# C rows of a state-space scan: spread by matmuls and copies, or stored to device memory and spread by one broadcasting transfer per pair

## The chip, the cores and the metric

One Trainium2 chip, eight cores, one program on all of them. Core c works for batch row c // 4 and for one tile of 128 positions of that row; it gets the positions up to the end of its tile, shifted to the end of 512 rows. The metric is the device time of the slowest core in microseconds (us).

## What is computed

A decoder of two layers, each of mixer, cross attention and expert network, with a residual addition after every part. The change is in the first part, a selective state-space mixer:

```python
ssm_in = x_conv @ W_xproj.T
dt_raw = ssm_in[..., :1]
B_ssm = ssm_in[..., 1:1 + d_state]
C_ssm = ssm_in[..., 1 + d_state:]
delta = jax.nn.softplus(dt_raw @ W_dt.T + b_dt)
A = -jnp.exp(A_log)
deltaA = jnp.exp(delta[..., None] * A)
deltaB_u = delta[..., None] * B_ssm[:, :, None, :] * x_conv[..., None]

def step(h, inp):
    dA, dBu, c = inp
    h = dA * h + dBu
    y = jnp.einsum('bds,bs->bd', h, c)
    return (h, y)
...
y = ys.transpose(1, 0, 2) + x_conv * D
y = y * jax.nn.silu(z)
return y @ W_out.T
```

There are 16 states (d_state), 256 inner channels and up to 512 positions.

## The kernel before, in words

Channels lie on partitions (two halves, DH), positions along the free axis. The 512 positions are worked in two halves b of S = 256, and the 16 states in 8 pairs, so the scan takes 16 pairs p: p = 0 to 7 in the first half, 8 to 15 in the second, whose scans begin from the last column of the first half's states.

One pair takes these steps, each on its own engine and all in the order in which the code is written; an engine never takes a later instruction first:

- TensorE spreads the pair's two B rows to all partitions (rows_b): a matmul with one column of the selection matrix pickb, broadcast, as weights, over parts, which holds the 32 rows of B and C in three bf16 pieces, so that their sum is the fp32 value. It does the same with the two C rows (rows_c, bank 1).
- ScalarE computes the decay exp(delta·A) into PSUM for both states (decay, L1128) and copies the spread C rows from PSUM to cbc (rows_c, L1136), which has two buffers.
- VectorE forms dbu = du · B (enter, L697, one pair ahead) and scans (scan, L711), four instructions a pair. In the second half a scan overwrites the state that the first half's pair left in hst, so it waits until that product has been read.
- GpSimd multiplies both states by their C rows (weigh, L485), hc = hst · cbc. It waits for the states, for c_ready, and for the gather of two pairs before.
- TensorE adds the products into a PSUM bank by matmuls with the identity (gather).

TensorE's order in step p of the loop is: a unit of a later stage's preparation (soft_unit, for some p), rows_b(p+2), rows_c(p+1), extras, gather(p−1). Among the extras is project(0) at p = 10, ahead of gather(9): the output projection of the first half. Its sum is added to the residual x_res by VectorE (mixed(0), L728) at the end of p = 10, ahead of the work on pair 12's dbu and of the scans of pair 11. GpSimd does part of a later stage's preparation between the pairs, such as the low pieces of the keys (low_keys, L441) after pair 3.

The last pair's product is made by VectorE (L766) so that it does not wait for GpSimd.

SyncE issues all transfers from one queue (SP in the rows). Before: the two halves of x, the packs first, inner, mixer, a flag tile and the two masks, then xatt, soft, moe0, linatt and moe1, all at the start without a wait. Then it waits for the low key pieces (xk_low) and issues 32 small transfers that place key pieces into slots (kz and kz_last, two for each of 8 slots and both heads of a pair), and later, as the queries' pieces come, 16 transfers of q_slots; the keys' and queries' slots are first read by the attention after the scan. At the end it stores the output.

```python
for slot, (_, k) in enumerate(SLOTS):
    for j in range(2):
        ...
        sp.dma_start(kz[at:at + HD, j], kparts[rows, k, 0:P]).then_inc(s["xk_slots"], 16)
        sp.dma_start(kz_last[at:at + HD, :, j, :], kparts[rows, k, P:KPAD]).then_inc(s["xk_slots"], 16)
```

Of the kernel before, what the change touches and what calls it, by code (L numbers as in the profile page):

```python
# [82 lines left out]
B_BANK = (0, 6)  # L83
C_BANK = 1
DA_BANK = (2, 3)
# [69 lines left out]
def build(nc, x_d, valid_d, mask_d, maskr_d, pack_d, out_d):  # L155

    with ExitStack() as ctx:
        def sb(name, shape, dt=F32):
            return ctx.enter_context(nc.sbuf_tensor(name, shape, dt))
# [45 lines left out]
        hst = sb("hst", [P, NS, DH, S])  # L205
        cbc = sb("cbc", [P, 2, 2, S])
        hc = sb("hc", [P, 2, 2, DH, S])
# [3 lines left out]
        def room(buffer, at, *shape):  # L211
# [67 lines left out]
            ssm_psum dt_psum part_hi parts_ready relu_ready exp_ready soft_ready small_ready lr_ready du_ready delta_ready  # L279
            b_psum c_psum da_ready c_ready dbu_ready h_ready hc_ready first_hc_ready last_hc_ready y_added  # L280
            yg_ready mix_out keep_ready
# [54 lines left out]
        def normalise(n, eng, ops):  # L336
# [10 lines left out]
                              ALU.mult).then_inc(s["weights_ready%d" % (n >= POOL_WEIGHTS)], 1)  # L347

        def weighed(eng, n):

            if n in SHARED_UNITS:
                eng.wait_ge(s["share_weighed"], SHARED_UNITS.index(n) + 1)
            else:
                eng.wait_ge(s["weighed"], 4 * (VECTOR_UNITS.index(n) + 1))
# [11 lines left out]
        @block.sync  # L366
        def _(sp):

            xv = x_d.rearrange("(t p) d -> p t d", p=P)
            for b in range(NB):  # L370
                sp.dma_start(x_res[:, b * TT:(b + 1) * TT, :], xv[:, b * TT:(b + 1) * TT, :]).then_inc(s["ld_x%d" % b], 16)
            for pk in ("first", "inner", "mixer", "xatt", "soft", "moe0", "linatt", "moe1"):
                sp.dma_start(w[pk]["all"][:, :], pack_d[pk]).then_inc(s["ld_" + pk], 16)
                if pk == "mixer":
                    sp.dma_start(valid[:, :], valid_d).then_inc(s["ld_valid"], 16)
                    sp.dma_start(mask_i[:, 0, :, :], mask_d).then_inc(s["ld_mask"], 16)
                    sp.dma_start(mask_i[:, 1, :, :], maskr_d).then_inc(s["ld_mask"], 16)


            sp.wait_ge(s["xk_low"], 1)  # L380
            sp.wait_ge(s["kz_zeroed"], 2)
            for slot, (_, k) in enumerate(SLOTS):
                for j in range(2):
                    at = SLOT * slot + HD * j
                    rows = slice(DK * j, DK * (j + 1))
                    sp.dma_start(kz[at:at + HD, j], kparts[rows, k, 0:P]).then_inc(s["xk_slots"], 16)
                    sp.dma_start(kz_last[at:at + HD, :, j, :], kparts[rows, k, P:KPAD]).then_inc(s["xk_slots"], 16)
            for b in range(NB):
                for slot, (q, _) in enumerate(SLOTS):
                    sp.wait_ge(s[("xq_high", "xq_middle", "xq_low")[q]], b + 1)  # L390
                    sp.dma_start(q_slots[SLOT * slot:SLOT * (slot + 1), b],
                                 qparts[:, b, q, :]).then_inc(s["xq_slots%d" % b], 16)

            sp.wait_ge(s["res"], at_res(5, 1))
            sp.dma_start(out_d, x_res[:, OWN, :]).then_inc(s["stored"], 16)
            sp.wait_ge(s["stored"], 16)

        @block.gpsimd
        def _(pool):
# [71 lines left out]
            def weigh(p):  # L471

                pool.wait_ge(s["h_ready"], 2 * p + 2)
                pool.wait_ge(s["c_ready"], p + 1)
                if p >= 2:
                    pool.wait_ge(s["y_added"], p - 1)
                i = p % PAIRS
                if p + 2 == NB * PAIRS:

                    for k in range(2):  # L480
                        nc.gpsimd.tensor_tensor(hc[:, p % 2, k], hst[:, 2 * i + k],
                                                cbc[:, p % 2, k:k + 1, :].to_broadcast([P, DH, S]),
                                                ALU.mult).then_inc(s["first_hc_ready" if k == 0 else "hc_ready"], 1)
                    return
                nc.gpsimd.tensor_tensor(hc[:, p % 2], hst[:, 2 * i:2 * i + 2],  # L485
                                        cbc[:, p % 2].rearrange("p k (o t) -> p k o t", o=1)
                                        .to_broadcast([P, 2, DH, S]), ALU.mult).then_inc(s["hc_ready"], 1)
# [58 lines left out]
        def _(dve):  # L546
# [71 lines left out]
            def less_high(b):  # L618
                dve.wait_ge(s["part_hi"], b + 1)
                v.tensor_tensor(rest[0:96, b, :], ps[0:96, BC_BANK[b], 0:S], parts[0:96, b, :],  # L620
                                ALU.subtract).then_inc(s["rest_ready"], 1)
# [140 lines left out]
            dve.wait_ge(s["h_ready"], 2 * NB * PAIRS)  # L762
            dve.wait_ge(s["c_ready"], NB * PAIRS)
            dve.wait_ge(s["y_added"], NB * PAIRS - 2)
            for k in range(2):
                v.tensor_tensor(hc[:, 1, k], hst[:, NS - 2 + k], cbc[:, 1, k:k + 1, :].to_broadcast([P, DH, S]),  # L766
                                ALU.mult).then_inc(s["last_hc_ready"], 1)
# [249 lines left out]
        def _(act):  # L1017
# [27 lines left out]
            def high_part(b):  # L1045
                act.wait_ge(s["ssm_psum"], b + 1)
                a.copy(parts[0:96, b, :], ps[0:96, BC_BANK[b], 0:S]).then_inc(s["part_hi"], 1)

            def step_abs(b):
                act.wait_ge(s["dt_psum"], b + 1)  # L1050
# [35 lines left out]
            step_exp(0)  # L1086
            step_square(0)
            step_relu(0)
            step_log(0)
# [41 lines left out]

            def rows_c(p):
                act.wait_ge(s["c_psum"], p + 1)
                if p >= 2:
                    act.wait_ge(s["hc_ready"], p - 1)
                a.copy(cbc[:, p % 2].rearrange("p k t -> p (k t)"), ps[:, C_BANK, :]).then_inc(s["c_ready"], 1)  # L1136

            def soft_unit(u):
# [22 lines left out]
            for p in range(NB * PAIRS):  # L1161
# [3 lines left out]
                decay(p, 1)  # L1165
                rows_c(p)
                if p == 0:
                    high_part(1)
                    whole_keys()
                if p == 1:  # L1170
# [158 lines left out]
        def _(pe):  # L1329
# [71 lines left out]

            def rows_c(p):
                if p >= 1:
                    pe.wait_ge(s["c_ready"], p)
                spread(C_BANK, p, NS, "c_psum")

            tap_rows(0)
# [9 lines left out]
            rows_b(0)  # L1417
            rows_c(0)
            pe.wait_ge(s["taps_added"], NB)
# [85 lines left out]
            for p in range(NB * PAIRS):  # L1505
# [5 lines left out]
                if p + 2 < NB * PAIRS:  # L1511
                    rows_b(p + 2)
                if p + 1 < NB * PAIRS:
                    rows_c(p + 1)
                if p == 0:
# [17 lines left out]
            def scores(b, g):  # L1533

                if g == 0:
                    pe.wait_ge(s["xk_slots"], 16 * 4 * len(SLOTS))
                    pe.wait_ge(s["xq_slots%d" % b], 16 * len(SLOTS))
                    if b == 0:

                        pe.wait_ge(s["dbu_ready"], NB * PAIRS)  # L1540
                        pe.wait_ge(s["c_ready"], NB * PAIRS)
                        pe.wait_ge(s["h_ready"], 2 * NB * PAIRS)
# [427 lines left out]
```

## Time and profile before

| what | value |
|---|---|
| time, median of 3 runs | 207.4 us (205.93 to 207.78) |
| the profiled execution | 208.59 us |
| its span on the slowest core (core 4) | 206.6 us |
| spans of the other cores | 199.7 to 205.1 us |
| busy on core 4: TensorE, VectorE, ScalarE, GpSimd | 170.0, 145.5, 102.8, 74.4 us |
| mean granted TensorE clock, core 4 | 0.917 of full |

The span goes from the first to the last instruction of one core; the time of the profiled execution has 2 us around it. All rows are of core 4 and count from the start of its span. PE is TensorE's matmuls, PEld its weight loads, DVE VectorE, ACT ScalarE, POOL GpSimd, SPq the queue of SyncE. A row of a timeline gives start, duration, engine, line, operation, what is written from what, the count that was merged, and in brackets the idle time of the engine before it with what ended it.

### The profile page before, as it was taken

The page shows a single profiled execution, that of the slowest core. Times are in us where ns is not written, and L with a number is a line of the kernel's source. Part 1 is how long each engine was busy: PE and PEld are TensorE (multiplying, and loading weights), DVE is VectorE, ACT ScalarE, POOL GpSimd, SP SyncE. Part 2 cuts the span into 40 slices and gives each one's busy share as a digit, 9 for nine tenths or more (in the row PEclk, how much of TensorE's full clock was granted, in tenths as well). Part 3 has the DMA queues.
Part 4 walks back from the last instruction along what each step waited for, and adds up shares of the span by engine and source line. Part 5 has one row for each costly group of instructions (what it writes and reads, how often), then busy time and mean ns, then how long its engine had stood idle before and what let it go on. Part 6 is the DMA issues. An engine that isn't in the chain of part 4 may idle for free.

```text
span 206.6 us, 2753 instructions; the slowest of 8 cores (199.7 to 206.6 us)
## 1 busy us (share of the span) xinstructions
PE 170.0 (82%) x895; PEld 105.0 (51%) x898; DVE 145.5 (70%) x327; ACT 102.8 (50%) x253; POOL 74.4 (36%) x71
## 2 busy tenths in 40 slices
PE   7787753987587859999498996996999999995993
PEld 2366531433253435654145742552657976844941
DVE  6658999999999999995964399769510061259335
ACT  2159985846686378893340672056264401047200
POOL 2144065474477567762620168034110000116010
PEclk9889699699999996999969999999579999578799
DMA  6899910000000000120002100000000000000000
GB/s 89 228 359 314 328 79 3 2 0 16 16 16 16 0 0 3 27 52 25 0 3 75 26 2 0 3 2 0 0 0 3 0 3 0 0 0 0 3 0 13
DMA packets 6893, 8.81 MB, mean 43 GB/s; under 512 B 2912, under 2 KB 5728, under 8 KB 6624
## 3 DMA queue, kind: packets, MB, share of 16 engines
q1 hardware_dynamic: 6880, 8.65, 14.6%
q8 instruction: 7, 0.11, 0.2%
q14 instruction: 6, 0.05, 0.1%
HBM read 7.20 MB, written 0.07 MB: 35 GB/s over the span
## 4 chain that ended last, share of the span: by engine, by line
PE 40%; DVE 32%; issue 12%; ACT 8%; DMA 3%; POOL 1%; SPq 1%; POOLq 0%; DVEq 0%; ACTq 0%
PE ps L1331 38%; DVE hst L711 13%; ACT ps L1128 3%; DMA w_inner<-pack_inner 3%; DVE xn L572 2%; DVE dbu L697 1%; PE ps L1339 1%; ACT att L1234 1%; DVE parts L626 1%; DVE relu_u L841 1%; DVE nmx L977 1%; DVE hc L935 1%; DVE nmx L981 1%; POOL rstd L408 1%; DVE oT L869 1%
## 5 line engine op out<-in xcount | busy, mean ns | idle before, releaser
L485 POOL TENSOR_TENSOR hc<-hst,cbc 128x1024 f32<-128x1024 f32 x14 | 33.0, 2358 | 31.3 <-DVE hst L711 31.3
L1331 PE MATMUL ps<-hc,w_first 128*128 128x512 f32 x64 | 33.1, 644 | 4.2 <-POOL hc L485 4.2
L1128 ACT ACTIVATE ps<-delta,acol 128x256 f32<-128x256 f32 x64 | 27.4, 467 | 13.1 <-DVE hst L711 13.0
L408 POOL TENSOR_TENSOR rstd<-veps,mhalf 128x2 f32<-128x2 f32 x10 | 7.4, 736 | 60.4 <-DVE veps L567 58.6
L711 DVE TENSOR_TENSOR_SCAN hst<-ps,hst,dbu 128x256 f32<-128x256 f32 x32 | 21.4, 729 | 0.5 <-issue 0.4
L697 DVE TENSOR_TENSOR dbu<-du,ps 128x1024 f32<-128x1024 f32 x16 | 19.5, 1218 | 1.3
L1331 PE MATMUL ps<-parts,pickb 96*128 96x256 bf16 x64 | 11.6, 286 | 10.2 <-ACT cbc L1136 10.2
L711 DVE TENSOR_TENSOR_SCAN hst<-ps,dbu 128x256 f32<-128x256 f32 x32 | 19.8, 670 | 0.0
L1331 PEld LDWEIGHTS ps<-hc,w_first 128*128 128x128 f32 x64 | 11.6, 196 | 15.7 <-issue 8.9
L1331 PEld LDWEIGHTS ps<-parts,pickb 96*128 96x128 bf16 x64 | 5.8, 104 | 17.3 <-ACT cbc L1136 12.7
L363 POOL TENSOR_TENSOR att<-att,keep 128x512 f32<-128x512 f32 x6 | 8.1, 1344 | 12.7 <-ACT att L1234 12.5
L1331 PE MATMUL ps<-w_moe,xnT 128*128 128x512 f32 (+1 forms) x28 | 11.4, 519 | 0.0
L1331 PE MATMUL ps<-k,w_soft 64*128 64x154 f32 x64 | 10.9, 334 | 0.0
L363 DVE TENSOR_TENSOR att<-att,keep 128x512 f32<-128x512 f32 (+1 forms) x12 | 9.8, 845 | 0.9 <-ACT att L1234 0.7
L1234 ACT ACTIVATE att<-ps 128x512 f32<-128x512 f32 (+1 forms) x18 | 8.2, 525 | 4.2 <-PE ps L1331 4.2
L572 DVE TENSOR_SCALAR xn<-x_res,mv,rstd 128x128 f32<-128x128 f32 x16 | 7.2, 485 | 4.1 <-POOL rstd L408 4.1
L1331 PE MATMUL ps<-parts 128*128 128x512 bf16 x25 | 8.8, 490 | 1.6 <-DVE parts L580 1.2
L1331 PEld LDWEIGHTS ps<-k,w_soft 64*128 64x128 f32 x64 | 9.6, 212 | 0.7 <-issue 0.5
L1136 ACT COPY cbc<-ps 128x512 f32<-128x512 f32 x16 | 9.2, 575 | 0.0
L1339 PE MATMUL ps<-w_first,xn 128*128 128x128 f32 x18 | 4.2, 306 | 5.9 <-DVE xn L572 5.9
L1023 ACT COPY xnT<-ps 128x256 f32<-128x256 f32 x8 | 3.0, 372 | 10.9 <-PE ps L1339 10.9
L1331 PE MATMUL ps<-xc_both,w_mixer 128*128 128x256 f32 (+1 forms) x16 | 5.3, 488 | 3.1 <-ACT zs L1042 2.5
(216 smaller groups left out, 347.5 us busy)
## 6 DMA issues: line engine op xcount, KB each, us to landing
w_soft<-pack_soft SPq DMA_DIRECT2D x1, 2060.0 KB, 17.6
w_xatt<-pack_xatt SPq DMA_DIRECT2D x1, 1041.0 KB, 10.6
q_slots<-qparts SPq DMA_DIRECT2D x16, 64.0 KB, 2.6
w_linatt<-pack_linatt SPq DMA_DIRECT2D x1, 897.0 KB, 20.1
w_moe<-pack_moe SPq DMA_DIRECT2D x1, 588.0 KB, 18.5
w_moe<-pack_moe SPq DMA_DIRECT2D x1, 580.0 KB, 20.9
w_mixer<-pack_mixer SPq DMA_DIRECT2D x1, 520.0 KB, 7.8
w_inner<-pack_inner SPq DMA_DIRECT2D x1, 512.0 KB, 5.7
```

What stands on the lines that cost most here:

```text
L363: ops.tensor_tensor(part, part, keep[:, i // 2, b:b + 1, :].to_broadcast([P, heads, S]), ALU.mult).then_inc(s["xm_ready%d" % (i == 1)], 1)
L408: nc.gpsimd.tensor_tensor(rstd[:, b, :], veps[:, b, :], mhalf[:, :], ALU.pow).then_inc(s["rstd_ready"], 1)
L485: nc.gpsimd.tensor_tensor(hc[:, p % 2], hst[:, 2 * i:2 * i + 2], cbc[:, p % 2].rearrange("p k (o t) -> p k o t", o=1) .to_broadcast([P, 2, ...
L572: ins = v.tensor_scalar(xn[:, b, t, :], x_res[:, b * TT + t, :], mv[:, b, t, 0:1], rstd[:, b, t:t + 1], ALU.subtract, ALU.mult)
L697: v.tensor_tensor(dbu[:, p % 2], du[:, b].rearrange("p (o a) t -> p o a t", o=1) .to_broadcast([P, 2, DH, S]), ps[:, B_BANK[p % 2], :].rea ...
L711: ins = v.tensor_tensor_scan(hst[:, n, dh, :], ps[:, DA_BANK[k], half_cols(dh)], dbu[:, p % 2, k, dh, :], first, ALU.mult, ALU.add)
L1023: a.copy(xt(b), ps[:, NORM_BANK[layer, b], 0:S]).then_inc(s["xt_ready"], 1)
L1128: ins = a.activation(ps[:, DA_BANK[k], half_cols(dh)], delta[:, b, dh, :], ACT.Exp, scale=acol[:, dh, n:n + 1])
L1136: a.copy(cbc[:, p % 2].rearrange("p k t -> p (k t)"), ps[:, C_BANK, :]).then_inc(s["c_ready"], 1)
L1234: a.activation(weights[(b * G + g) % 3][:, 2 * i:2 * i + n, :].rearrange("p j t -> p (j t)"), ps[:, SCORE_BANK[i], 0:n * S], ACT.Silu, sca ...
L1331: return nc.tensor.matmul(out, lhsT, rhs, start=start, stop=stop, **kw)
L1339: ins = nc.tensor.transpose(ps[:, NORM_BANK[layer, b], tile_cols(i)], xn[:, b, t, :], ident)
```

## The change

C is no longer spread by TensorE and copied by ScalarE. ScalarE copies the 32 rows of B and C of a half in fp32 from PSUM to a small tile c_rows (rows_copied, once for each half: after the square of the step size, and in step p = 0 after high_part(1)). SyncE stores them to a tensor in device memory, c_dram, and for each pair issues one transfer that reads the pair's two rows (2 KB) for all 128 partitions and writes 256 KB into cbc, which now has three buffers with a semaphore each. From pair 3 on, such a spread waits until the product of three pairs before has been made, since it overwrites its buffer. GpSimd and, for the last pair, VectorE wait for the buffer's semaphore. VectorE's less_high(1) also waits for the copy of the second half's rows.

The transfers stand in SyncE's one queue, in this order: x, first, inner, mixer with flags and masks, xatt; the store of the first half's rows; the spreads of pairs 0 to 2; the packs soft, moe0, linatt and moe1, each followed by one spread (pairs 3 to 6); the store of the second half's rows; the spread of pair 7; the wait for xk_low and the 32 slot transfers; the spreads of pairs 8 to 15; q_slots.

```diff
-            for pk in ("first", "inner", "mixer", "xatt", "soft", "moe0", "linatt", "moe1"):
+            def load(pk):
                 sp.dma_start(w[pk]["all"][:, :], pack_d[pk]).then_inc(s["ld_" + pk], 16)
+            for pk in ("first", "inner", "mixer", "xatt"):
+                load(pk)
...
+            def store_rows(b):
+                sp.wait_ge(s["rows_copied"], b + 1)
+                sp.dma_start(c_dram[b], c_rows[:, b, :]).then_inc(s["rows_stored"], 16)
+            def spread_c(p):
+                b, i = divmod(p, PAIRS)
+                if i == 0:
+                    sp.wait_ge(s["rows_stored"], 16 * (b + 1))
+                if p >= C_BUFS:
+                    sp.wait_ge(s["hc_ready"], p - C_BUFS + 1)
+                sp.dma_start(cbc[:, p % C_BUFS].rearrange("p k t -> p (k t)"),
+                             c_dram[b, NS + 2 * i:NS + 2 * i + 2].rearrange("(o k) t -> o (k t)", o=1)
+                             .to_broadcast([P, 2 * S])).then_inc(s["c_ready%d" % (p % C_BUFS)], 16)
+            store_rows(0)
+            for p in range(C_BUFS):
+                spread_c(p)
+            for n, pk in enumerate(("soft", "moe0", "linatt", "moe1")):
+                load(pk)
+                spread_c(C_BUFS + n)
+            store_rows(1)
+            spread_c(C_BUFS + 4)
             sp.wait_ge(s["xk_low"], 1)
...
+            for p in range(C_BUFS + 5, NB * PAIRS):
+                spread_c(p)
...
+        def c_landed(eng, p):
+            eng.wait_ge(s["c_ready%d" % (p % C_BUFS)], 16 * (p // C_BUFS + 1))
...
-                pool.wait_ge(s["c_ready"], p + 1)
+                c_landed(pool, p)
...
+                if b:
+                    dve.wait_ge(s["rows_copied"], b + 1)
...
+            def rows_copied(b):
+                act.wait_ge(s["ssm_psum"], b + 1)
+                if b == 0:
+                    act.wait_ge(s["rest_ready"], 1)
+                a.copy(c_rows[:, b, :], ps[0:32, BC_BANK[b], 0:S]).then_inc(s["rows_copied"], 1)
...
-            def rows_c(p):
-                act.wait_ge(s["c_psum"], p + 1)
-                if p >= 2:
-                    act.wait_ge(s["hc_ready"], p - 1)
-                a.copy(cbc[:, p % 2].rearrange("p k t -> p (k t)"), ps[:, C_BANK, :]).then_inc(s["c_ready"], 1)
...
-                if p + 1 < NB * PAIRS:
-                    rows_c(p + 1)
```

SyncE's queue before, from the xatt pack on (the slot transfers go on in this manner, 32 in all):

```order
L373 DMA w_xatt<-pack_xatt 128x2082
L373 DMA w_soft<-pack_soft 128x4120
L373 DMA w_moe<-pack_moe 128x1176
L373 DMA w_linatt<-pack_linatt 128x1794
L373 DMA w_moe<-pack_moe 128x1160
L386 DMA kz<-kparts 8x8x128
L387 DMA kz_last<-kparts 8x8x32
```

The same queue now, from the soft pack to the first slots (c_dram holds the rows, cbc is the tile that GpSimd reads):

```order
L380 DMA w_soft<-pack_soft 128x4120
L402 DMA cbc<-c_dram 128x512
L380 DMA w_moe<-pack_moe 128x1176
L402 DMA cbc<-c_dram 128x512
L380 DMA w_linatt<-pack_linatt 128x1794
L402 DMA cbc<-c_dram 128x512
L380 DMA w_moe<-pack_moe 128x1160
L402 DMA cbc<-c_dram 128x512
L393 DMA c_dram<-c_rows 32x256
L402 DMA cbc<-c_dram 128x512
L420 DMA kz<-kparts 8x8x128
L421 DMA kz_last<-kparts 8x8x32
```

Four packs have moved behind the first store and spreads, and a spread stands behind each of them; the slots come after pair 7's spread. The end of the slots in the queue now:

```order
L420 DMA kz<-kparts 8x8x128
L421 DMA kz_last<-kparts 8x8x32
L402 DMA cbc<-c_dram 128x512 x8
L427 DMA q_slots<-qparts 16x8x256 x16
L431 DMA out<-x_res 128x128
```

The eight spreads of the second half stand behind the last slot. TensorE before, around the projection of the first half (parts,pickb are B and C rows, hc,w_first is a gather, the one ahead of w_mixer,yg that of pair 8, w_mixer,yg the projection):

```order
L1331 MATMUL ps<-parts,pickb 128x256 x4
L1331 MATMUL ps<-xc_both,skip 128x256 x2
L1331 MATMUL ps<-hc,w_first 128x512 x2
L1331 MATMUL ps<-parts,pickb 128x256 x4
L1331 MATMUL ps<-w_mixer,yg 128x128 x4
L1331 MATMUL ps<-hc,w_first 128x512 x2
```

And the same place now:

```order
L1372 MATMUL ps<-parts,pickb 128x256 x2
L1372 MATMUL ps<-xc_both,skip 128x256 x2
L1372 MATMUL ps<-hc,w_first 128x512 x2
L1372 MATMUL ps<-parts,pickb 128x256 x2
L1372 MATMUL ps<-w_mixer,yg 128x128 x4
L1372 MATMUL ps<-hc,w_first 128x512 x2
```

Two of four row matmuls are gone from each group; the projection stands behind the gather of pair 8 as before.

## Rows read from the trace of the kernel before

**Rows 1.** Busy time by stretch: length, PE, PEld, DVE, ACT, POOL, clock, DMA, GB/s.
```profile
25.00:60.00 35.00, 24.62 (x86) 11.91 (x86) 34.02 (x51) 23.99 (x57) 19.67 (x11) 0.94 0.09 27
60.00:72.00 12.00, 10.15 (x45) 5.72 (x44) 11.79 (x17) 6.90 (x17) 8.13 (x4) 1.00 0.06 9
72.00:90.00 18.00, 15.45 (x64) 8.99 (x63) 17.14 (x27) 14.95 (x38) 12.06 (x9) 0.91 0.06 14
35.00:40.00 5.00, 4.29 (x10) 1.72 (x11) 4.90 (x8) 4.62 (x12) 3.40 (x2) 0.66 0.01 2
```

**Rows 2.** The page's chain that ended last, share of the span by engine.
```profile
PE 40%; DVE 32%; issue 12%; ACT 8%; DMA 3%; POOL 1%; SPq 1%; POOLq 0%; DVEq 0%; ACTq 0%
```

**Rows 3.** The page's costliest groups: busy us and mean ns, then idle before.
```profile
L1331 PE MATMUL ps<-parts,pickb 96*128 96x256 bf16 x64 | 11.6, 286 | 10.2 <-ACT cbc L1136 10.2
L1136 ACT COPY cbc<-ps 128x512 f32<-128x512 f32 x16 | 9.2, 575 | 0.0
```

**Rows 4.** Timeline of SyncE's queue: issues of packs, mask, first and last slot.
```profile
2.26 0.43 SPq L373 DMA_DIRECT2D w_inner<-pack_inner  x1
...
3.68 0.68 SPq L376 DMA_DIRECT2D mask_i<-mask  x1
...
5.83 0.45 SPq L373 DMA_DIRECT2D w_soft<-pack_soft  x1
...
45.18 0.79 SPq L386 DMA_DIRECT2D kz<-kparts  x1
...
65.49 0.61 SPq L387 DMA_DIRECT2D kz_last<-kparts  x1
```

**Rows 5.** Timeline of ScalarE, first step sizes and B, C rows.
```profile
15.62 0.36 ACT L1047 CAST parts<-ps 96x256 bf16<-96x256 f32 x1
...
16.55 0.72 ACT L1062 ACTIVATE du<-expu,sq_shift 128x512 f32<-128x512 f32 x1
```

**Rows 6.** Timeline of GpSimd: products of pairs 0, 4, 8 and 13.
```profile
27.86 2.36 POOL L485 TENSOR_TENSOR hc<-hst,cbc 128x1024 f32<-128x1024 f32 x1 [10.09 <-DVE hst L711]
...
47.21 2.36 POOL L485 TENSOR_TENSOR hc<-hst,cbc 128x1024 f32<-128x1024 f32 x1 [0.83 <-DVE hst L711]
...
64.21 2.36 POOL L485 TENSOR_TENSOR hc<-hst,cbc 128x1024 f32<-128x1024 f32 x1 [1.54 <-DVE hst L711]
...
85.20 2.36 POOL L485 TENSOR_TENSOR hc<-hst,cbc 128x1024 f32<-128x1024 f32 x1 [1.55 <-DVE hst L711]
```

**Rows 7.** Transfers: count, KB each, median us from issue to landing.
```profile
x_res<-x SPq DMA_DIRECT2D x2, 128.0 KB, 2.5
mask_i<-mask SPq DMA_DIRECT2D x1, 256.0 KB, 7.6
...
out<-x_res SPq DMA_DIRECT2D x1, 64.0 KB, 1.6
```

**Rows 8.** Timeline of VectorE: the residual addition of the first half.
```profile
72.25 0.39 DVE L728 TENSOR_TENSOR x_res<-ps,x_res 128x256 f32<-128x256 f32 x1
```

**Rows 9.** Timeline of TensorE: gathers, B and C rows, projection.
```profile
35.09 0.39 PE L1331 MATMUL ps<-parts,pickb 96*128 96x256 bf16 x2 [2.61 <-ACT cbc L1136]
36.10 3.68 PE L1331 MATMUL ps<-hc,w_first 128*128 128x512 f32 x4 [0.62 <-POOL hc L485]
39.58 0.64 PE L1331 MATMUL ps<-parts,pickb 96*128 96x256 bf16 x4
...
66.70 1.90 PE L1331 MATMUL ps<-hc,w_first 128*128 128x512 f32 x4
68.44 0.38 PE L1331 MATMUL ps<-parts,pickb 96*128 96x256 bf16 x2
...
69.75 1.06 PE L1331 MATMUL ps<-w_mixer,yg 128*128 128x128 f32 x8
...
87.91 1.88 PE L1331 MATMUL ps<-hc,w_first 128*128 128x512 f32 x4
```

**Rows 10.** Timeline of all engines: TensorE's first matmul on w_inner.
```profile
8.05 0.70 PE L1331 MATMUL ps<-xnT,w_inner 128*128 128x259 f32 x2 [0.83 <-DMA w_inner<-pack_inner]
```

More of the change, by code:

```diff
@@ L83 @@
 B_BANK = (0, 6)
-C_BANK = 1
+C_BUFS = 3
 DA_BANK = (2, 3)
@@ L205, in build @@
         hst = sb("hst", [P, NS, DH, S])
-        cbc = sb("cbc", [P, 2, 2, S])
+        cbc = sb("cbc", [P, C_BUFS, 2, S])
+        c_rows = sb("c_rows", [32, NB, S])
+        c_dram = nc.dram_tensor("c_dram", (NB, 32, S), F32).ap()
         hc = sb("hc", [P, 2, 2, DH, S])
@@ L279, in build @@
             ssm_psum dt_psum part_hi parts_ready relu_ready exp_ready soft_ready small_ready lr_ready du_ready delta_ready
-            b_psum c_psum da_ready c_ready dbu_ready h_ready hc_ready first_hc_ready last_hc_ready y_added
+            b_psum rows_copied rows_stored da_ready c_ready0 c_ready1 c_ready2 dbu_ready h_ready hc_ready first_hc_ready last_hc_ready y_added
             yg_ready mix_out keep_ready
@@ L481, in weigh @@
                         nc.gpsimd.tensor_tensor(hc[:, p % 2, k], hst[:, 2 * i + k],
-                                                cbc[:, p % 2, k:k + 1, :].to_broadcast([P, DH, S]),
+                                                cbc[:, p % C_BUFS, k:k + 1, :].to_broadcast([P, DH, S]),
                                                 ALU.mult).then_inc(s["first_hc_ready" if k == 0 else "hc_ready"], 1)
@@ L485, in weigh @@
                 nc.gpsimd.tensor_tensor(hc[:, p % 2], hst[:, 2 * i:2 * i + 2],
-                                        cbc[:, p % 2].rearrange("p k (o t) -> p k o t", o=1)
+                                        cbc[:, p % C_BUFS].rearrange("p k (o t) -> p k o t", o=1)
                                         .to_broadcast([P, 2, DH, S]), ALU.mult).then_inc(s["hc_ready"], 1)
@@ L762, in _ @@
             dve.wait_ge(s["h_ready"], 2 * NB * PAIRS)
-            dve.wait_ge(s["c_ready"], NB * PAIRS)
+            last = (NB * PAIRS - 1) % C_BUFS
+            c_landed(dve, NB * PAIRS - 1)
             dve.wait_ge(s["y_added"], NB * PAIRS - 2)
             for k in range(2):
-                v.tensor_tensor(hc[:, 1, k], hst[:, NS - 2 + k], cbc[:, 1, k:k + 1, :].to_broadcast([P, DH, S]),
+                v.tensor_tensor(hc[:, 1, k], hst[:, NS - 2 + k], cbc[:, last, k:k + 1, :].to_broadcast([P, DH, S]),
                                 ALU.mult).then_inc(s["last_hc_ready"], 1)
@@ L1087, in _ @@
             step_square(0)
+            rows_copied(0)
             step_relu(0)
@@ L1165, in _ @@
                 decay(p, 1)
-                rows_c(p)
                 if p == 0:
                     high_part(1)
+                    rows_copied(1)
                     whole_keys()
@@ L1400, in rows_b @@
                 spread(B_BANK[p % 2], p, 0, "b_psum")
[L1402 to L1405, printed above, removed]
             tap_rows(0)
@@ L1417, in _ @@
             rows_b(0)
-            rows_c(0)
             pe.wait_ge(s["taps_added"], NB)
@@ L1540, in scores @@
                         pe.wait_ge(s["dbu_ready"], NB * PAIRS)
-                        pe.wait_ge(s["c_ready"], NB * PAIRS)
                         pe.wait_ge(s["h_ready"], 2 * NB * PAIRS)
```

## The prediction, blind

> **What bounds the kernel now.** I read first the busy time by stretch. The change acts in the scan of the mixer, from 22 to 95 us, and there the reader is to see one full engine: VectorE works 34.02 of 35 us between 25 and 60, 11.79 of the next 12 and 17.14 of the next 18 [rows 1]. ScalarE, GpSimd and TensorE have room in the same stretches. So a pair of states lasts as long as VectorE's own work on it, and what takes work from TensorE and ScalarE shortens nothing by itself. The chain that ended last gives ScalarE 8% and "issue" 12% [rows 2], but its steps within the scan are the last semaphore ahead of a VectorE instruction that had hardly an idle moment; the stretch decides, not the chain.
>
> Second, what is removed: 64 row-spreading matmuls of 286 ns, half of them for C, and 16 copies of 575 ns on ScalarE [rows 3], 32 × 0.286 = 9.2 us and 16 × 0.575 = 9.2 us of engines that don't set the pace.
>
> Third, since C will come from SyncE's queue (SP), the rows of that queue. It is one line: what stands behind a waiting or a slow issue waits too. In the kernel before it holds 32 issues for kz and kz_last, the first at 45.18 us, the last from 65.49 to 66.10, about 0.6 us each [rows 4]: 20.9 us in which SP does nothing else, which nobody feels, since the slots are read only after the scan.
>
> **The change part by part.** Pairs are numbered 0 to 15; pair 8 opens the second half.
>
> *C rows of pairs 0 to 7.* The first copy of the rows (96 partitions take 0.36 us; I take that for 32 as well) fits on ScalarE behind the square that ends at 17.27 [rows 5]. The store and three spreads then have until pair 0's product starts at 27.86 [rows 6]. One issue costs 0.43 to 0.68 us [rows 4], landing takes 1.6 us for 64 KB to device memory and 2.5 us for 128 KB in a quiet queue [rows 7]: copied at 17.7, stored at about 20, spread by 24. In time, even if ScalarE's 0.4 us shifts what follows. Spreads 3 to 7 wait for the products of pairs 0 to 4 and are issued at about 30, 36, 40, 45 and 50, each two pairs or more ahead of its reader. The packs in between are far ahead of their readers too. Cost nothing; the cover is those two pairs.
>
> *C rows of pair 8.* Its spread stands behind all 32 issues of kz. These now start behind the spread of pair 7, which waits until pair 4's product has ended, 47.21 + 2.36 = 49.57 [rows 6]. One issue of a 256 KB tile, 0.68 as for the mask [rows 4], and the slots begin at 50.2 in place of 45.18. With the same 20.9 us they end at 71.1, and only then is the spread of pair 8 issued. Landing, counted from the issue's start: no row shows a 256 KB transfer in a quiet queue. From below 1.6 us (64 KB), from above 7.6 us (the 256 KB mask with the weights in flight) [rows 7]. I take 3.0, nearest to the 2.5 of x_res, plus 128 KB more. So C lands at 74.1, and pair 8's product, which started at 64.21, starts at 74.2.
>
> The Trainium skill (DMA: Bandwidth & Descriptors, section "Anatomy of one DMA — SWDGE (gpsimd) path") fits a transfer issued from GpSimd with 2.0 us plus its bytes at 436 GB/s; no run here shows that path, and by it the landing would be an estimated 2.6 us and the sum 0.4 us smaller.
>
> *Who waits.* GpSimd waits in its own order, and TensorE waits in the gather of pair 8. Behind that gather in TensorE's order stands the projection of the first half, and for its sum VectorE waits with the residual addition, at 72.25 in the kernel before [rows 8]. VectorE's queue is in order, so the scans of pairs 11 to 15 wait with it. How late may pair 8 be? Product 2.36 us, 0.13 to the gather (66.57 to 66.70), 1.74 to the next matmul, 0.38 for B rows, 1.06 for the projection [rows 6, 9]: 5.7 us, so a start after 66.5 is felt one for one. 74.2 is 7.7 too late.
>
> On top comes TensorE's clock. It will have had nothing to do since 66. In the kernel before it idled 2.61 us up to 35.09; the next gather took 3.48 us to the next matmul in place of 1.74 [rows 9], with the granted clock at 0.66 of full on average over those 5 us [rows 1], so part of it at the lower level, 1.2 GHz. I take that gather time here: +1.7. Then 74.2 + 2.36 + 0.1 + 3.48 + 0.38 + 1.06 = 81.6 in place of 72.25: **VectorE stands 9.4 us.** Lower bound with 1.6 us of landing and a full clock: 72.7 + 5.7 = 78.4, or 6.1 us. Upper bound with 7.6 us and the projection at the lower clock too: 78.7 + 8.8 = 87.5, or 15 us.
>
> Afterwards VectorE goes on at its old pace: TensorE's gathers of pairs 9 and 10 are made up before VectorE needs the B rows of pair 13, since TensorE needs some 3 us there and VectorE works 5 us first. Nothing downstream had been waiting for something else, so the whole rest of the kernel moves.
>
> *What is gained.* On TensorE the gather of pair 13 stood behind C rows until 87.91, though its product had ended at 85.20 + 2.36 = 87.56 [rows 6, 9]; from there the order runs to the end of the scan without a long gap: 0.3 us. If VectorE's idle time in the three stretches all went, 2.0 us [rows 1]; I take 0.3, as its gaps have no C in them. The later packs leave the start to w_inner, for which TensorE waited 0.83 us [rows 10]; that pack is issued at 2.26, 3.6 us ahead of the first of them [rows 4], so I take 0 of these 0.83.
>
> *What is exposed.* C rows filled gaps on TensorE. Without them the gap ahead of the gather of pair 5 grows to about 2.7 us, as long as the one that let the clock fall at 35. B rows are two pairs ahead there: 0, at most the 1.7 us of one slow gather.
>
> Sum: 9.4 − 0.3 = 9.1 us. Against the profiled execution, 208.6, that makes 217.7; the median of the runs shown, 207.4, lies 1.2 lower and gives **216.5 us**.
>
> **The rivals.**
>
> *Landing is slow.* 128 partitions read the same 2 KB, while nothing else is in flight; by the mask's 7.6 us the stall grows to 14 or 15 us: 207.4 + 14 = 221. For it: no such read is in the trace. Against it: the mask's time was mostly a queue.
>
> *Landing is quick and the clock holds.* 6.1 − 0.3: 213.2. Against it: an idle time four times the one that let the clock fall.
>
> *The relief is real.* If ScalarE's copies and the matmuls were what VectorE waited for, the three stretches lose their 2.0 us: 207.4 + 9.4 − 2.0 = 214.8. Against it: hardly any of VectorE's gaps is put down to either.
>
> *No stall, on the other side.* The 0.6 us per issue is a pace that SP kept because nothing stood behind, and 32 issues go by faster. It decides at a spread that lands by 66.5: issue by 63.5, so 32 issues in 13.3 us, 0.42 us each. The cheapest issues in the trace, of whole packs, take 0.43 [rows 4], and the slots kept 20.9 / 32 = 0.65 us each with a DMA share of 0.06 to 0.09 [rows 1, 4]. If it came, pair 8 would be in time and only the gain stays: 207.1, or 205.4 with all of VectorE's gaps gone.
>
> The Trainium skill bears on this rival (DMA: Bandwidth & Descriptors, section "Issuing engines are not separate DMA queues"): issuing from several engines saves only the sequencer's time, which it calls usually small beside the transfer. Read as a rule, 32 issues on one queue would hold up little and the time would be that of this rival; the trace does not agree, since these transfers carry 16 and 4 KB and each costs SP 0.6 us.
>
> **How the numbers follow.** My forecast 0.73, slow landing 0.09, quick landing 0.08, real relief 0.05, no stall 0.05 (of it 0.03 at 207.1 and 0.02 at 205.4). A difference of 1%, 2.1 us, is about what a measurement of this kernel can tell. So slower 0.95, same 0.03, faster 0.02. The range takes in quick landing and real relief with a little more, and reaches to the slow landing: 212.5 to 221.
>
> **What would show it right or wrong.** Right: the slots are issued from about 50 to 71; the eight spreads follow them; GpSimd's product of pair 8 waits some 10 us and is put down to the transfer into cbc; TensorE idles about 10 us ahead of its gather, which then takes over 3 us; VectorE shows one gap of about 9 us ahead of its residual addition and otherwise its old spacing. Wrong: the spread of pair 8 is issued before 64, or VectorE's gap is filled, or another wait (pair 0's C after 27.9, or the soft pack) appears in the first half.

## The result: 219.05 us, 5.7% slower

| kernel | median of its runs, us | lowest to highest |
|---|---|---|
| before (4 runs) | 207.58 | 205.93 to 207.78 |
| after (4 runs) | 219.05 | 217.45 to 220.13 |

The ratio is 1.0566, with a 95% interval of 1.0435 to 1.0698: 11.5 us by the medians. Medians, here and below, are of all runs, while ratios and their intervals compare only runs in the faster of the chip's two states, so the two can differ, as they do in experiment 6. The prediction said 216.5 us, within 212.5 to 221. Its mechanism was the one that came; two terms of its sum were too small.

The profile after is of core 7, the slowest, with a span of 217.9 us. First the busy time by stretch (length, PE, PEld, DVE, ACT, POOL, clock, DMA share, GB/s):

```profile
25.00:60.00 35.00, 26.88 (x70) 13.00 (x70) 33.92 (x50) 20.49 (x51) 20.61 (x12) 0.78 0.69 161
60.00:72.00 12.00, 4.34 (x19) 2.42 (x17) 10.98 (x16) 4.91 (x13) 1.41 (x1) 0.83 0.10 18
72.00:90.00 18.00, 10.82 (x38) 6.24 (x39) 7.33 (x13) 5.91 (x17) 11.61 (x8) 0.73 0.34 85
```

Up to 60 us VectorE is as full as it was, 33.92 of 35 us against 34.02 [rows 1]: the first half of the scan lost and gained nothing. Nearly all of the loss is in the last line: 7.33 of 18 us, where it had been 17.14.

Next the page's chain that ended last, by engine. SPq and DMA now stand in it with 10% and 8%, where they had 1% and 3% [rows 2].

```profile
PE 40%; DVE 13%; issue 13%; SPq 10%; DMA 8%; POOL 7%; ACT 7%; POOLq 0%; DVEq 0%; ACTq 0%
```

The queue of SyncE shows the cause (start, duration, line, what is written from what):

```profile
16.41 0.34 SPq L393 DMA_DIRECT2D c_dram<-c_rows  x1
17.93 1.28 SPq L402 DMA_DIRECT2D cbc<-c_dram  x3
...
48.34 0.32 SPq L402 DMA_DIRECT2D cbc<-c_dram  x1
48.77 0.78 SPq L420 DMA_DIRECT2D kz<-kparts  x1
49.61 0.63 SPq L421 DMA_DIRECT2D kz_last<-kparts  x1
50.28 0.60 SPq L420 DMA_DIRECT2D kz<-kparts  x1
...
69.17 0.62 SPq L421 DMA_DIRECT2D kz_last<-kparts  x1
69.89 24.31 SPq L402 DMA_DIRECT2D cbc<-c_dram  x8
```

The 32 slot issues run from 48.77 to 69.79, 21.0 us in one piece, and only then comes the spread of pair 8. In the kernel before the same issues ran from 45.18 [rows 4]; all that is new is when they start and what stands behind them.

What waits for that spread is GpSimd's product of pair 8. In its rows (in brackets the idle time ahead and what ended it) the pairs of the first half wait for VectorE's scan alone, as before [rows 6], and pair 8 waits for the transfer:

```profile
26.61 2.35 POOL L521 TENSOR_TENSOR hc<-hst,cbc 128x1024 f32<-128x1024 f32 x1 [7.89 <-DVE hst L749]
...
74.63 2.34 POOL L521 TENSOR_TENSOR hc<-hst,cbc 128x1024 f32<-128x1024 f32 x1 [13.22 <-DMA cbc<-c_dram]
```

Then TensorE, in the rows that answer to [rows 9]: idle for 12.5 us, a gather of 3.57 us up to the next matmul, the two B rows, the projection:

```profile
77.02 3.78 PE L1372 MATMUL ps<-hc,w_first 128*128 128x512 f32 x4 [12.49 <-POOL hc L521]
80.59 0.64 PE L1372 MATMUL ps<-parts,pickb 96*128 96x256 bf16 x2
81.02 1.36 PE L1372 MATMUL ps<-w_mixer,yg 128*128 128x128 f32 x8
82.22 1.88 PE L1372 MATMUL ps<-hc,w_first 128*128 128x512 f32 x4
```

And last VectorE, whose residual addition of the first half stood at 72.25 on core 4 without a wait [rows 8]:

```profile
68.42 2.67 DVE L749 TENSOR_TENSOR_SCAN hst<-ps,hst,dbu 128x256 f32<-128x256 f32 x4
82.42 0.42 DVE L766 TENSOR_TENSOR x_res<-ps,x_res 128x256 f32<-128x256 f32 x1 [11.33 <-PE ps L1372]
```

**By stage, over all cores.** The cores differ by several us in when they begin and end, so I divide every core's own trace at three VectorE instructions: the first dbu of the scan, the residual addition of the first half (the stretch up to it is called d1 below) and the multiplication with the gate of the second half (from the addition to it: d2). Means of the eight cores in us, worked out from the start times of these rows:

| kernel | up to first dbu | d1 | d2 | rest | span |
|---|---|---|---|---|---|
| before | 22.03 | 49.56 | 22.98 | 108.50 | 203.07 |
| after | 21.90 | 60.19 | 23.49 | 108.79 | 214.36 |

In the kernel before, d1 is the same on every core (49.54 to 49.59). Of the 11.3 us that the mean span grew, 10.6 lie in d1 and 0.5 in d2. From the issue of pair 8's spread to the start of its product took 3.24 to 4.74 us, 4.12 on average; I call that the landing.

### The profile page after: what moved, and what is told of

Read it like the earlier page. It is cut to its first block, busy times and chain, and to the rows that moved or that the text cites. A ratio compares the mean times of both kernels' runs of the same rounds, so it can differ in the third digit from the quotient of the medians.

```text
span 217.9 us, 2685 instructions; the slowest of 8 cores (211.8 to 217.9 us)
## 1 busy us (share of the span) xinstructions
PE 171.5 (79%) x866; PEld 104.4 (48%) x866; DVE 145.7 (67%) x327; ACT 95.2 (44%) x239; POOL 74.8 (34%) x71
## 4 chain that ended last, share of the span: by engine, by line
PE 40%; DVE 13%; issue 13%; SPq 10%; DMA 8%; POOL 7%; ACT 7%; POOLq 0%; DVEq 0%; ACTq 0%
PE ps L1372 39%; DMA cbc<-c_dram 5%; POOL hc L521 5%; SPq L421 5%; SPq L420 5%; DMA w_inner<-pack_inner 3%; DVE xn L608 1%; ACT ps L1175 1%; PE ps L1380 1%; ACT att L1275 1%; DVE hst L749 1%; DVE relu_u L880 1%; DVE nmx L1016 1%; DVE hc L974 1%; DVE nmx L1020 1%
## 5 line engine op out<-in xcount | busy, mean ns | idle before, releaser
L1372 PE MATMUL ps<-hc,w_first 128*128 128x512 f32 x64 | 36.9, 709 | 23.4 <-POOL hc L521 23.2
L1372 PEld LDWEIGHTS ps<-hc,w_first 128*128 128x128 f32 x64 | 12.6, 217 | 37.4 <-POOL hc L521 26.4
L1372 PE MATMUL ps<-w_moe,xnT 128*128 128x512 f32 (+1 forms) x28 | 11.4, 519 | 0.0
L1372 PE MATMUL ps<-parts 128*128 128x512 bf16 x28 | 9.6, 488 | 1.2 <-DVE parts L616 1.2
L766 DVE TENSOR_TENSOR x_res<-ps,x_res 128x256 f32<-128x256 f32 x2 | 0.8, 418 | 11.3 <-PE ps L1372 11.3
L1372 PE MATMUL ps<-w_linatt,absu 128*128 128x512 f32 x12 | 7.8, 799 | 0.0
L1352 ACT ACTIVATE att<-ps,nmx 128x154 f32<-128x154 f32 x16 | 6.0, 392 | 3.2 <-DVE nmx L1020 3.2
```

The costliest lines, as they stand in the source:

```text
L1372: return nc.tensor.matmul(out, lhsT, rhs, start=start, stop=stop, **kw)
```

## The experiments

The theory: the position of eight spreads behind 32 issues of some 0.65 us makes the stall, and slow landing and TensorE's lower clock add to it. The rivals: the transfer itself is slow wherever it stands; the split of the packs costs; or something else in the change does. Unless another is named, the diffs are against the kernel after. Ratios are to the kernel before, measured beside each experiment, with the 95% interval in brackets.

**1. Spreads between the slots.** Each of the spreads of pairs 8 to 15 is issued behind four slot issues.

```diff
-            for p in range(C_BUFS + 5, NB * PAIRS):
-                spread_c(p)
+                for p in (C_BUFS + 5 + slot,):
+                    spread_c(p)
```

> Only the order in SyncE's queue is changed: behind every four slot issues stands one spread of pairs 8 to 15. Queue theory (the 32 slot issues ahead of pair 8's spread are the whole cost): pair 8's product waits for no transfer, VectorE's gap of 9 to 12 us ahead of the first residual addition is gone, from the first dbu to that addition 49.6 us as in the kernel before in place of 59.2 to 61.3, time 207.3 us (206 to 209). Rival, the 16 spreads cost by themselves (4 MB more through the queue, or their store and landing): 212 us or more. Rival, what was taken from TensorE and ScalarE is worth something once the stall is gone: 205.5 us or less.

Measured: 208.43 us against 207.39 of the kernel before, ratio 1.0073 (1.0031 to 1.0114). The whole stall is gone: d1 is 49.56 on average, the 49.56 of before to the hundredth, with every transfer, matmul and copy of the change still as it is. On core 7, the slowest here too, pair 8's spread is issued behind the first four slots, and GpSimd's product of pair 8 waits for the scan alone:

```profile
55.01 0.32 SPq L402 DMA_DIRECT2D cbc<-c_dram  x1
...
63.86 2.36 POOL L521 TENSOR_TENSOR hc<-hst,cbc 128x1024 f32<-128x1024 f32 x1 [1.55 <-DVE hst L749]
```

VectorE runs from the scan into the residual addition without a wait:

```profile
69.32 2.67 DVE L749 TENSOR_TENSOR_SCAN hst<-ps,hst,dbu 128x256 f32<-128x256 f32 x4
71.91 0.40 DVE L766 TENSOR_TENSOR x_res<-ps,x_res 128x256 f32<-128x256 f32 x1
```

So the position in the queue is the cause of nearly all of it, and a transfer of 256 KB that takes some 4 us to land adds nothing to d1 where it starts two pairs ahead.

**2. Eight issues fewer ahead.** The spreads of pairs 8 to 10 stand behind 24 slot issues, the other five behind the last eight.

```diff
-            for p in range(C_BUFS + 5, NB * PAIRS):
-                spread_c(p)
+                for p in {5: (8, 9, 10), 7: (11, 12, 13, 14, 15)}.get(slot, ()):
+                    spread_c(p)
```

> The spreads of pairs 8 to 10 stand behind 24 slot issues in place of 32, those of 11 to 15 behind the last 8. Queue theory: 8 issues of 0.65 us fewer, the spread is issued 5.2 us earlier, at about 65, the stall shrinks by as much, from 10.6 us on average to 5.4, time 213.5 us (212 to 215.5). Rival, the stall has another cause that doesn't scale with the issues ahead (the landing or the hand-over between engines): 217 us or more.

Measured: 213.55 us, ratio 1.0306 (1.0218 to 1.0395), d1 54.76 on average. The stall, d1 less the 49.56 of before, falls from 10.63 to 5.20 us: 5.43 less for eight issues, which at the 0.65 us from one to the next are 5.2; the landing was also 0.16 shorter in this run (3.96 on average). One issue ahead costs one issue's time, as a queue in order would have it. By the same slope the stall would be gone at 16 fewer; that is an estimate, which no run has. Core 2:

```profile
65.48 0.62 SPq L421 DMA_DIRECT2D kz_last<-kparts  x1
66.19 1.33 SPq L402 DMA_DIRECT2D cbc<-c_dram  x3
...
70.01 2.35 POOL L521 TENSOR_TENSOR hc<-hst,cbc 128x1024 f32<-128x1024 f32 x1 [7.07 <-DMA cbc<-c_dram]
```

**3. Own rows in place of one row for all.** Each spread reads 256 KB of x, 2 KB for each partition from its own place, and the scan is weighed with these numbers in place of C, so that only the source of the transfer differs.

```diff
-                             c_dram[b, NS + 2 * i:NS + 2 * i + 2].rearrange("(o k) t -> o (k t)", o=1)
-                             .to_broadcast([P, 2 * S])).then_inc(s["c_ready%d" % (p % C_BUFS)], 16)
+                             x_d.rearrange("(p t) d -> p (t d)", p=P)).then_inc(s["c_ready%d" % (p % C_BUFS)], 16)
```

> Every spread reads 256 KB of the input x, another 2 KB for each partition, in place of the same two rows of C for all: C is replaced by x, so the mixer's sum is another one; queue, sizes and waits stay. Theory, the read of one 2 KB row by all 128 partitions is what makes landing slow (3.2 to 4.7 us from issue to the product's start): landing 2.5 to 3.0 us, 1.2 us less on average, time 217.5 us. Rival, 256 KB take that long in a quiet queue from anywhere: landing 3.2 to 4.7 us as before, 219 us.

Measured: 217.58 us, ratio 1.0501 (1.0422 to 1.058), which overlaps with the kernel after. The stages are finer: landing 3.12 us on average in place of 4.12, d1 59.32 in place of 60.19, 0.87 less. On core 7, the same in both:

```profile
70.48 1.44 SPq L402 DMA_DIRECT2D cbc<-x  x3
...
74.09 2.34 POOL L520 TENSOR_TENSOR hc<-hst,cbc 128x1024 f32<-128x1024 f32 x1 [12.09 <-DMA cbc<-x]
```

From 70.48 to 74.09 are 3.61 us; after took 74.63 − 69.89 = 4.74. So about 1 us of the landing goes with the source, one row of c_dram for all partitions against own rows of x; the other 3 us are what 256 KB from a separate place for each partition take as well. The size is rough, since the unchanged spread averaged 3.96 us in experiment 2 and 4.63 in experiment 4. And x is another tensor than c_dram, so whether it is the shared row or the place in memory is not shown. The three transfers issued one behind the other are not the reason: in experiment 1 they go singly, and the cores still have medians of 3.2 to 4.7 us, core 7 the highest:

```profile
cbc<-c_dram SPq DMA_DIRECT2D x8, 256.0 KB, 4.7
```

**4. TensorE kept busy in the gap.** 54 matmuls, whose results nobody reads, fill the wait ahead of the gather of pair 8.

```diff
                     skipped(1)
+                    keep_warm(54, 1)
```

> TensorE gets 54 matmuls of no use (the ones that keep it busy elsewhere, into a free bank) ahead of the gather of pair 8, some 11.8 us at the full clock, so that it isn't idle while C is under way. Clock theory: the gather takes 1.74 us to the next matmul in place of 3.57, B rows 0.2 and the projection up to 0.5 us less; VectorE's gap is 2.0 to 2.5 us shorter, time 216.8 us. Rival, the clock has no part in the stall (the end is set by the landing alone): 219 us; if the added work is still running when C lands, 219 us or more with the gather late.

Measured: 216.44 us, ratio 1.0459 (1.0374 to 1.0545). d1 is 58.63, 1.56 less than after, although the landing was 0.51 longer in this run (4.63): about 2.1 us come back. The interval of the ratio overlaps with that of the kernel after, so the stage carries this, not the time. On core 7, TensorE and then GpSimd:

```profile
64.87 11.82 PE L1372 MATMUL ps<-parts 128*128 128x512 bf16 x54
77.64 1.98 PE L1372 MATMUL ps<-hc,w_first 128*128 128x512 f32 x4 [0.95 <-POOL hc L521]
79.46 0.38 PE L1372 MATMUL ps<-parts,pickb 96*128 96x256 bf16 x2
79.69 1.05 PE L1372 MATMUL ps<-w_mixer,yg 128*128 128x128 f32 x8
```
```profile
75.25 2.34 POOL L521 TENSOR_TENSOR hc<-hst,cbc 128x1024 f32<-128x1024 f32 x1 [13.33 <-DMA cbc<-c_dram]
```

The granted clock, by stretch, first after, then this kernel, both on core 7:

```profile
65.00:83.00 18.00, 5.98 (x16) 3.27 (x17) 6.63 (x11) 1.75 (x4) 7.71 (x4) 0.62 0.30 74
```
```profile
65.00:83.00 18.00, 16.79 (x75) 7.98 (x73) 8.75 (x16) 2.71 (x7) 7.75 (x4) 1.00 0.26 75
```

At the full 2.4 GHz the gather takes 1.82 us to the next matmul in place of 3.57, and every later row of the chain is shorter too. d2 is also 23.01 on all eight cores here, where two cores of after had 24.91.

**5. All packs first.** Experiment 1, with the eight packs at the start, as the kernel before has them. (The edit of experiment 1 is left out here.)

```diff
-            for pk in ("first", "inner", "mixer", "xatt"):
+            for pk in ("first", "inner", "mixer", "xatt", "soft", "moe0", "linatt", "moe1"):
                 load(pk)
...
-            for n, pk in enumerate(("soft", "moe0", "linatt", "moe1")):
-                load(pk)
+            for n in range(4):
                 spread_c(C_BUFS + n)
```

> As e1_interleaved, but all eight packs are issued at the start, ahead of the first store, as in the kernel before. Theory: 4.1 MB in front of it make the first store and spreads land some 6 us later, pair 0's product starts at about 30 in place of 27; but in the first half no scan of VectorE waits for a product, GpSimd has 1 to 3 us to spare in each pair and TensorE's B rows are two pairs ahead, so from the first dbu to the first residual addition it stays within 1 us of 49.6, time 208.5 us (207.5 to 210). Rival, a late C stalls the scan wherever it comes: that stretch 52 us or more, time 211 us or more.

Measured: 211.12 us, ratio 1.0176 (1.0099 to 1.0253), d1 52.07. My theory allowed 1 us and the rival was right: here the packs do stand in the way. On core 5 the store is issued at 17.17, as early as in the kernel after, but the first spread, which waits for the store's landing, only at 30.12, where after had 17.93; the product of pair 0 follows at 34.57:

```profile
17.17 0.34 SPq L393 DMA_DIRECT2D c_dram<-c_rows  x1
30.12 18.76 SPq L402 DMA_DIRECT2D cbc<-c_dram  x7
```
```profile
34.57 2.34 POOL L520 TENSOR_TENSOR hc<-hst,cbc 128x1024 f32<-128x1024 f32 x1 [17.30 <-DMA cbc<-c_dram]
```

It is the store that stood behind the packs: on this core it landed 12.9 us after its issue, where after has 1.5, and the last of the four packs landed at about 30.0 too (issued at 8.07, landing 21.9). The spread then took 4.45 us to the product's start, no longer than in the quiet queue of the second half. So the later place of the packs is a needed part of the change and no cost of it, and I had expected the wrong thing of a late C in the first half: the B rows of pair 4 stand behind the gather of pair 0 in TensorE's order, and the gather came late and at a low clock, so that VectorE waited 5.06 us for them at 41.21.

```profile
36.97 3.78 PE L1371 MATMUL ps<-hc,w_first 128*128 128x512 f32 x4 [7.29 <-POOL hc L520]
40.54 0.63 PE L1371 MATMUL ps<-parts,pickb 96*128 96x256 bf16 x2
```
```profile
41.21 1.22 DVE L734 TENSOR_TENSOR dbu<-du,ps 128x1024 f32<-128x1024 f32 x1 [5.06 <-PE ps L1371]
```

**6 and 8. Work taken off VectorE.** Experiment 1 (as 6) and the kernel before (as 8), each with the casts and the subtraction that make the second half's lower pieces of B and C, and the second half's du, moved from VectorE to GpSimd.

```diff
+                    later_parts()
+                if p == 4:
+                    later_du()
...
+                if b:
+                    return
                 dve.wait_ge(s["delta_ready"], b + 1)
...
                     less_high(1)
-                    middle_parts(1)
-                    low_parts(1)
```

Here later_parts and later_du hold the same operations on the same tiles as nc.gpsimd instructions.

> As e1_interleaved, and 2.3 us of VectorE's work within the scan of the first half go to GpSimd: the middle and low pieces of the second half's rows (casts of 1.22 us, a subtraction of 0.42) and the second half's product du (0.69). Theory, VectorE's own work sets the pace of the scan: from the first dbu to the first residual addition 47.3 us in place of 49.56, time 206.2 us. Rival, GpSimd becomes the bound there (three more instructions ahead of pair 1's product, one ahead of pair 5's): 49.5 us or more in that stretch, time 208 us or more.

> The kernel before, C by matmuls and copies, with the same 2.3 us of VectorE's work moved to GpSimd. Theory, VectorE sets the pace in it as well: the stretch 47.3 us in place of 49.56, time 205.1 us, ratio 0.989. Rival, ScalarE's copies and TensorE's C rows take up the gained time: 207 us, ratio 0.997 or more.

Measured: 207.22 us, ratio 0.9917 (0.986 to 0.9975), for the first; 205.76, ratio 0.9921 (0.9884 to 0.9958), for the second, against 207.49 of the kernel before. d1 falls from 49.56 to 47.14 and 47.15, the same 2.4 us with C spread by transfers as with C spread by TensorE and ScalarE. It is VectorE's own work that paces the scan, as the first step of the prediction has it, and the matmuls and copies that the change takes away add nothing to that. The kernel of experiment 8 is 0.8% faster than the kernel before, and so than both. On experiment 6's core 5, from the first dbu to the residual addition are 70.86 − 23.73 = 47.13 us:

```profile
23.73 1.22 DVE L758 TENSOR_TENSOR dbu<-du,ps 128x1024 f32<-128x1024 f32 x1
...
70.86 0.40 DVE L789 TENSOR_TENSOR x_res<-ps,x_res 128x256 f32<-128x256 f32 x1
```

**7. The C rows' matmuls kept, unread.** Experiment 1, and TensorE still spreads the C rows into the bank that the change leaves free, where nobody reads them.

```diff
+                if p + 1 < NB * PAIRS:
+                    pe.wait_ge(s["da_ready"], 2 * p + 2)
+                    for k in range(2):
+                        n = NS + 2 * ((p + 1) % PAIRS) + k
+                        mm(ps[:, 1, half_cols(k)], pickb[0:96, n:n + 1].to_broadcast([96, P]),
+                           parts[0:96, (p + 1) // PAIRS, :], skip_group_check=True)
```

> As e1_interleaved, with the row matmuls of C still made by TensorE at their old place, after the decay of the pair before, into a free bank that nobody reads. Theory, what e1 is slower than the kernel before (1.0031 to 1.0114) is TensorE's clock, which falls more often without them (0.90 to 0.945 granted on the cores against 0.917 to 0.949): time 207.3 us, ratio 0.998 to 1.002, and the stretch from the first residual addition to the gating of the second half is 22.9 to 23.1 us on all cores, while two cores of e1 show 24.88. Rival, it is the spreads or the later packs: 208.4 us as e1.

Measured: 208.03 us, ratio 1.0026 (0.999 to 1.0063); experiment 1 had 1.0073 (1.0031 to 1.0114). The two intervals overlap, so the time alone tells nothing. The stages do: d2 is 22.97 to 22.99 on all eight cores, where experiment 1 had 24.88 on two of them (23.49 on average). What sets these two apart in experiment 1 is the granted clock from 75 to 97 us. Core 0, which had 24.88, and core 1, which had 22.99:

```profile
75.00:97.00 22.00, 19.83 (x68) 10.64 (x67) 17.66 (x25) 13.33 (x32) 11.17 (x9) 0.84 0.28 65
```
```profile
75.00:97.00 22.00, 18.55 (x76) 9.61 (x75) 18.82 (x27) 14.73 (x36) 11.60 (x10) 1.00 0.32 65
```

Over all cores this stretch has a clock of 0.92 to 1.00 before and in this kernel, and the two 0.84 of experiment 1 are its only values below that. By count: a d2 above 24.8 stands on 16 of 48 cores in the six kernels without C rows' matmuls and without other filler (after, experiments 1, 2, 3, 5 and 6), and on none of 24 in the three that have these matmuls (before, and experiments 7 and 8). So they had held TensorE's clock up towards the end of the scan. They are not the only work that does: experiment 4, without them, has a clock of 1.00 in this stretch on all eight cores, behind its 54 matmuls. The 0.7% that experiment 1 stays behind the kernel before is only partly told by this: 0.5 us of d2 on the mean core is 0.25%, and in the profiled executions the mean spans are but 0.17 us apart (203.24 and 203.07).

## Why the prediction was right, point by point

**VectorE sets the pace; relief of the others gains nothing.** Right. d1 of experiment 1 equals that of before with the copies and half of the row matmuls gone, and experiments 6 and 8 shorten it by VectorE's work alone. The rival "the relief is real" is out.

**The queue.** Right in place and in size. On core 7 the slots took 21.0 us from 48.77 on (said: 20.9 from 50.2 on core 4); counted from each core's first dbu, they begin after 27.3 us where I had 27.5. Experiments 1 and 2 show that this position is the cause. The rival "no stall" needed 0.42 us an issue; with something waiting behind them the issues kept 0.60 to 0.63 us each (the first 0.78), 0.65 from one to the next.

The Trainium skill (DMA: Bandwidth & Descriptors, section "Issuing engines are not separate DMA queues") says that initiating on several engines saves only the sequencer's time, which it calls usually small beside the transfer. Read as a rule for a whole queue, that would have made this rival the likeliest; the runs here differ, since with 32 issues that time was 21.0 us and eight of them were worth 5.4. The Trainium skill also advises to coalesce many small transfers into one large one (DMA: Bandwidth & Descriptors, section "Rules for kernel authors"). The trace fits this, since 16 and 4 KB cost the queue the same 0.6 us, but no run here joins them.

**The stall of 9.4 us.** The sum holds term by term but for two. On core 7 the time of the residual addition without a stall is 82.42 less the stall of 60.98 − 49.56 = 11.42, so 71.00:

| term, us | predicted | core 7 |
|---|---|---|
| spread issued, counted from the addition without a stall | 71.1 − 72.25 = −1.15 | 69.89 − 71.00 = −1.11 |
| landing, to the product's start | 3.1 | 4.74 |
| product to addition, TensorE at a low clock | 81.6 − 74.2 = 7.4 | 82.42 − 74.63 = 7.79 |
| stall | 9.4 | 11.42 |

In the first term two small errors cancel: from pair 7's spread to the first slot were 0.43 us, said 0.68, and from there to pair 8's spread 21.1, said 20.9.

The step that was mis-sized is "I take 3.0, nearest to the 2.5 of x_res, plus 128 KB more": to the product's start, said 3.1, it measured 4.74 here and 4.12 on the mean core. The bounds of 1.6 and 7.6 held it, and my choice leaned on a row whose partitions read their own places; experiment 3, where they do so, gives 3.12. The other is the clock: I took the lower level for the gather alone, and the B rows and the projection ran slow as well (0.43 us to the next matmul and 1.36 us, where experiment 4 has 0.23 and 1.05). Experiment 4 gives its whole price, 2.1 us, where I had 1.7. Since 11.4 lies between 9.4 and the slow landing's 14, the rivals "quick landing" and "slow landing" both missed: the clock fell, and the landing was slower than in a guess from quiet rows and far from the mask's 7.6.

**C of the first half in time, at no cost.** Right for this order: pair 0's product waits for the scan, not for C. Its cover was thinner than I wrote: pair 0's spread, issued at 17.93, took 5.6 us to land, 3.1 us ahead of the product at 26.61, where I had nearly 4. Experiment 5 shows that with the packs ahead the same chain of store and spread comes several us too late.

**The gain of 0.3 us.** Missed. The gather of pair 13 no longer stands behind C rows: GpSimd's product ends at 95.41 + 2.35 = 97.76, and it starts at 97.81. But d2 was 23.01 on the six cores without the fall of the clock, 22.98 before, so nothing of it reached the gate's multiplication.

```profile
97.81 1.98 PE L1372 MATMUL ps<-hc,w_first 128*128 128x512 f32 x4 [0.84 <-POOL hc L521]
```

**What is exposed.** The wait ahead of the gather of pair 5 came as said (2.73 us, said about 2.7), with a gather of 3.36 us up to the next matmul, and cost VectorE nothing there. What I did not look for is the same effect at the scan's end: 1.9 us of d2 on two cores of after, 0.5 on the mean core. Experiment 7 shows, on experiment 1, that the missing matmuls bring it about; on the kernel after itself it was not tried.

```profile
54.09 3.57 PE L1372 MATMUL ps<-hc,w_first 128*128 128x512 f32 x4 [2.73 <-POOL hc L521]
57.45 0.84 PE L1372 MATMUL ps<-w_xatt,w_soft 128*128 128x154 f32 x4
```

**What stays open.** Why the landing of the same transfer differs between cores, 3.24 to 4.74 us; why the clock falls at the scan's end on some cores and not on others; and what makes up the rest of experiment 1's 0.7%.

## What to carry to other kernels

SyncE's queue of transfers behaved here as an engine in order. Before a latency-critical transfer goes into it, count the issues ahead of it and multiply by their measured time, however small their bytes; issues that nobody felt become a stall as soon as something urgent stands behind them. Taking work from engines that don't set the pace gained nothing here (d1 49.56 us with it and without), and may cost the clock that this work had kept up. Where a wait is added, follow the waiting engines one by one to the one that is full, and price the last stretch at the lower clock.

## What the runs showed of the hardware that was not expected

- A spread of 256 KB from device memory costs the queue 0.32 us to issue, half of a slot transfer of 4 KB (0.62 us).
- The same 256 KB landed 1.0 us later when all partitions read one row of 2 KB of c_dram than when each read its own 2 KB of x (4.12 and 3.12 us on average; 3.96 and 4.63 in two other runs of the first).
- Removing matmuls made other matmuls slower: without the C rows, two of eight cores of experiment 1 fell to a mean clock of 0.84 between 75 and 97 us and took 1.9 us more to the gate's multiplication; with the same matmuls put back, unread, no core was below 0.92 and none took longer. The 54 unread matmuls of experiment 4, ahead of this stretch, kept all eight cores at 1.00 as well.
- A store of 32 KB landed 12.9 us after its issue with four packs in flight ahead of it, and 1.5 us in the kernel after, without them (core 5 of both).
